# Scattering the expert results to token order during the experts, in place of gathering them at the end

**Profile.** How to read it: one execution, slowest core, us unless ns; L and a number is a source line. 1 busy time by engine, 2 the same in 40 slices (tenths; PEclk the granted TensorE clock), 3 DMA queues, 4 the chain that set the end, 5 groups by cost and what they waited for, 6 DMA issues and landing times.

```text
span 1264.2 us, 16350 instructions
## 1 busy us (share of the span) xinstructions
PE 1119.3 (89%) x6436; PEld 668.2 (53%) x6436; DVE 802.2 (63%) x1411; ACT 589.1 (47%) x887; POOL 164.0 (13%) x163
## 2 busy tenths in 40 slices
PE   3548989789889767999999997999999999999993
PEld 2325455455454233444444444777777787785441
DVE  4577888987988954332441223777767766763765
ACT  3745674874777654430220213555555555552210
POOL 0000010001000000000057600000000000000775
PEclk8669899889899897999999998999999999999997
DMA  8150140035005126750035533999999999994776
GB/s 326 50 182 17 34 150 17 34 118 202 14 1 170 47 62 162 245 230 1 1 134 208 194 100 117 290 312 300 276 328 313 288 270 285 271 245 149 215 229 214
DMA packets 181388, 215.03 MB, mean 170 GB/s; under 512 B 90816, under 2 KB 126272, under 8 KB 180800
## 3 DMA queue, kind: packets, MB, share of 16 engines
q1 hardware_dynamic: 171072, 180.43, 47.7%
q0 software_dynamic: 10240, 33.56, 8.1%
HBM read 125.62 MB, written 67.37 MB: 153 GB/s over the span
## 4 chain that ended last, share of the span: by engine, by line
PE 50%; DMA 4%; DVE 2%; POOL 2%; issue 1%; ACT 1%; DVEq 0%; POOLq 0%
PE banks L1361 20%; PE banks L1316 13%; PE banks L1373 10%; PE banks L1340 7%; DMA rows_mem<-expert_rows,small_u 3%; POOL rows_mem L678 2%; DVE X L1920 1%; DMA expert_rows<-arena 1%; PE banks L1297 0%; DVE arena L1883 0%; ACT X L928 0%; DVE arena L1851 0%; DVE arena L1727 0%; DVEq L1922 0%; DVE X L1859 0%
## 5 line engine op out<-in xcount | busy, mean ns | idle before, releaser
L1361 PE MATMUL banks<-rows_mem,arena 128*128 128x256 f16 (+1 forms) x2304 | 259.2, 274 | 6.6 <-DVE arena L1883 5.7
L1361 PEld LDWEIGHTS banks<-rows_mem,arena 128*128 128x128 f16 (+1 forms) x2304 | 235.5, 107 | 32.8 <-issue 7.3
L1316 PE MATMUL banks<-rowsT_mem,arena 128*128 128x512 f16 x924 | 205.2, 383 | 8.1 <-DVE arena L1745 6.0
L1316 PEld LDWEIGHTS banks<-rowsT_mem,arena 128*128 128x128 f16 x924 | 90.8, 99 | 120.1 <-DVE arena L1745 6.8
L678 POOL DMA_INDIRECT rows_mem<-expert_rows,small_u x64 | 70.8, 1106 | 463.0 <-DMA expert_rows<-arena 443.8
L1373 PE MATMUL banks<-arena 128*128 128x512 f16 (+1 forms) x576 | 129.7, 379 | 0.4 <-DVE arena L1903 0.4
L1340 PE MATMUL banks<-arena 128*128 128x512 f16 x528 | 114.8, 379 | 0.8 <-DVE arena L1854 0.8
L958 ACT ACTIVATE arena<-banks 128x512 f32<-128x512 f32 x44 | 26.2, 595 | 178.1 <-PE banks L1316 178.1
L1851 DVE SCALAR_TENSOR_TENSOR arena<-banks,arena 128x512 f32<-128x512 f32 x44 | 30.4, 691 | 96.9 <-ACT arena L958 95.8
L1373 PEld LDWEIGHTS banks<-arena 128*128 128x128 f16 (+1 forms) x576 | 56.2, 98 | 61.9 <-issue 0.8
L990 ACT ACTIVATE arena<-banks 128x256 f32<-128x256 f32 (+1 forms) x96 | 36.8, 384 | 108.0 <-PE banks L1361 106.1
(11 more groups left out here) (200 smaller groups left out, 1557.5 us busy)
## 6 DMA issues: line engine op xcount, KB each, us to landing
dispatched_rows<-arena SPq DMA_DIRECT2D x4, 4096.0 KB, 15.5
expert_rows<-arena SPq DMA_DIRECT2D x32, 512.0 KB, 5.6
rows_mem<-in_L_ffn_w_gate_dram SPq DMA_DIRECT2D x16, 704.0 KB, 6.2
rows_mem<-in_L_ffn_w_up_dram SPq DMA_DIRECT2D x16, 704.0 KB, 7.8
arena<-in_L_ffn_w_gate_dram SPq DMA_DIRECT2D x16, 704.0 KB, 5.4
arena<-in_L_ffn_w_up_dram SPq DMA_DIRECT2D x16, 704.0 KB, 7.1
shared_pairs<-arena SPq DMA_DIRECT2D x3, 2816.0 KB, 24.0
rows_mem<-in_L_ffn_w_down_dram SPq DMA_DIRECT2D x16, 512.0 KB, 4.5
```

Of the source, the lines that this page charges most:

```text
L1316: last = pe.matmul(bank[gate_bank(b, c) + w], wt[:, wp, j, c * P:(c + 1) * P], XRT[:, b, xp, j, :], start=(n == 0 and j == 0), stop=(n == ...
L1361: last = pe.matmul(bank[2 + c][0:fn, w * CAP:(w + 1) * CAP], wt[:, wp, j, f0:f0 + fn], erT[s][:, xp, j, :], start=(n == 0 and j == 0), sto ...
```

**Starting point.**

- time, median of 3 runs: 1264.64 us (1264.01 to 1264.87)
- time of the profiled execution: 1266.05 us
- its span on the core: 1264.2 us
- TensorE (PE) busy: 1119.3 us, 89%
- VectorE (DVE) busy: 802.2 us, 63%
- ScalarE (ACT) busy: 589.1 us, 47%
- GpSimd (POOL) busy: 164.0 us, 13%
- moved by DMA: 215.03 MB
- PE busy from 760 to 1000 us, during the experts: 233.4 of 240 us
- mean DMA share in that stretch: 0.98
- POOL gathers from `expert_rows`: 64, from issue to landing 4.0 us (median)

**Reference program.**

```python
E, K, F, FS, CAP = 32, 4, 352, 1408, 256
w_topk, sel = jax.lax.top_k(softmax(x @ w_router), K)
order = jnp.argsort(sel.reshape(-1))
pos = jnp.arange(T * K) - starts[sorted_e]
valid = pos < CAP
buf = zeros((E, CAP + 1, H)).at[sorted_e, where(valid, pos, CAP)].set(x[order // K])[:, :CAP]
g = einsum('ech,ehf->ecf', buf, w_gate)
u = einsum('ech,ehf->ecf', buf, w_up)
y = einsum('ecf,efh->ech', silu(g) * u, w_down)
wv = w_topk.reshape(-1)[order] * valid
out = zeros((T, H)).at[tok].add(y[sorted_e, minimum(pos, CAP - 1)] * wv[:, None])
sh = silu(x @ sw_gate) * (x @ sw_up) @ sw_down
out = out + sigmoid(x @ w_shared_gate) * sh
return inp + out
```

**Patch.** The results of an expert are no longer stored in slot order and gathered at the end. Each result tile is scattered by POOL, right after VectorE's copy, to its place in token order (`choice_rows`: row tile, choice, row). For that POOL needs a table that says for every slot which choice fills it: SyncE's queue first stores a default table in DRAM, POOL scatters the number of each choice to its slot with 64 indirect transfers, and loads the table back as 128 x 64 words. There are four result buffers in place of two. SyncE's queue fills the choice rows with zeros early in the kernel (16 MB), since choices beyond an expert's 256 rows are never written. At the end it loads four choices of a row tile at once with a plain transfer of 1 MB, four tiles ahead, and VectorE adds from there.

```diff
@@ -84,7 +84,7 @@
 NP = len(SHARED_PIECES)
 FCH = [(0, 128), (128, 128), (256, 96)]
 SLOTS = E * CAP
-NGR = 11
+NGR = 4
 MAGIC = 12582912.0
 TAB = 3 * P + E + 1 + NT * TOPK + 1
 TINY = 1e-6
...
@@ -100,7 +100,8 @@
     dispatched = nc.dram_tensor("dispatched_rows", [SLOTS + NT * P * TOPK, 2 * D], F16, kind="Internal").ap()
     normed_rows = nc.dram_tensor("normed_rows", [NT * P, 2 * D], F16, kind="Internal").ap()
     shared_pairs = [nc.dram_tensor(f"shared_pairs{w}", [P, 2 * DC * FS], F16, kind="Internal").ap() for w in range(3)]
-    expert_out = nc.dram_tensor("expert_rows", [SLOTS, D], F32, kind="Internal").ap()
+    choice_out = nc.dram_tensor("choice_rows", [NT * P * TOPK + SLOTS, D], F32, kind="Internal").ap()
+    slot_choice = nc.dram_tensor("slot_choices", [SLOTS + NT * P * TOPK, 1], U32, kind="Internal").ap()
 
     with ExitStack() as stack:
         def sb(name, shape, dt):
...
@@ -426,9 +432,9 @@
         erT = [rows_mem[:, 4352 + 1024 * s:5376 + 1024 * s].bitcast(F16).rearrange("p (a j t) -> p a j t", a=2, j=DC) for s in range(2)]
         esilu = part(15104, 768).rearrange("p (j t) -> p j t", j=3)
         eh = [part(15872 + 768 * s, 768).bitcast(F16).rearrange("p (a j t) -> p a j t", a=2, j=3) for s in range(2)]
-        ey = [part(17408 + 1024 * s, 1024).rearrange("p (c h) -> p c h", c=2) for s in range(2)]
-
-        grow = [rows_mem[:, 512 * s:512 * (s + 1)] for s in range(NGR)]
+        ey = [part(at, 1024).rearrange("p (c h) -> p c h", c=2) for at in (17408, 18432, 13056, 14080)]
+
+        grow = [rows_mem[:, TOPK * D * s:TOPK * D * (s + 1)].rearrange("p (k c) -> p k c", k=TOPK) for s in range(NGR)]
         hS2 = part(5632, FSC * SEQ).bitcast(F16).rearrange("p (a j t) -> p a j t", a=2, j=FSC)
         siluS2 = part(11264, 1536).rearrange("p (s c) -> p s c", s=3)
 
...
@@ -483,6 +489,11 @@
                 sp.dma_start(dispatched[n * rows:(n + 1) * rows, :].rearrange("(n p) c -> p n c", p=P),
                              zero.bitcast(F16).unsqueeze(1).to_broadcast([P, rows // P, 2 * D])).then_inc(rows_cleared, 16)
 
+            def clear_choices(n):
+                rows = NT * P * TOPK // BATCH
+                sp.dma_start(choice_out[n * rows:(n + 1) * rows, :].rearrange("(n p) c -> p n c", p=P),
+                             zero.unsqueeze(1).to_broadcast([P, rows // P, D])).then_inc(rows_cleared, 16)
+
             def inputs_a():
                 for b in range(1, BATCH):
                     sp.wait_ge(q_intT, 12 * b - 4)
...
@@ -505,6 +516,10 @@
                 for b in range(BATCH):
                     wait(sp, c_proj, 2 * b)
                     sp.dma_start(ctT, ctxT[b].rearrange("(k p) n -> p k n", p=P)).then_inc(ctxT_in, 16)
+                    if b == 0:
+                        sp.wait_ge(zeroed, 1)
+                    for n in ((0,), (1,), (2, 3), ())[b]:
+                        clear_choices(n)
                     yield
 
             def load_rowsT(b):
...
@@ -523,7 +538,7 @@
                 yield
 
             def weights_s():
-                sp.wait_ge(rows_cleared, 16 * BATCH)
+                sp.wait_ge(rows_cleared, 2 * 16 * BATCH)
                 sp.wait_ge(a_used, BATCH)
                 for n, (src, c0, cn) in enumerate(SHARED_PIECES):
                     wait(sp, sw_lo, n - 2)
...
@@ -557,15 +572,14 @@
                 sp.dma_start_transpose(erT[s].rearrange("p a j t -> p (a j) t"),
                                        dispatched[e * CAP:(e + 1) * CAP, :]).then_inc(er_in[s], 16)
 
-            def store_expert(e, s):
-                wait(sp, e_y, 2 * e + 4)
-                sp.dma_start(expert_out[e * CAP:(e + 1) * CAP, :].rearrange("(c p) h -> p c h", p=P), ey[s]).then_inc(y_out[s], 16)
-
             sp.wait_ge(sw_lo, NP)
             for w in range(3):
                 sp.dma_start(shared_pairs[w], sw16[w].rearrange("p a n -> p (a n)")).then_inc(pairs_kept, 16)
             sp.wait_ge(scattered, 16 * NT * TOPK)
             load_gate_up(0, 0)
+            sp.wait_ge(choices_ready, 1)
+            sp.dma_start(slot_choice[0:SLOTS, :].rearrange("(c p) a -> p (c a)", p=P), slot_at,
+                         allow_slow_non_contiguous=True).then_inc(slots_empty, 16)
             load_rows(0, 0)
             load_rows(1, 1)
             load_down(0, 0)
...
@@ -590,9 +604,7 @@
 
             def two_experts(i):
                 expert_dma(2 * i + 1, 1, False)
-                store_expert(2 * i, 0)
                 expert_dma(2 * i + 2, 0, False)
-                store_expert(2 * i + 1, 1)
 
             for i in range(0, 2 * DC):
                 two_experts(i)
...
@@ -603,19 +615,29 @@
                 two_experts(i)
             expert_dma(E - 3, 1, True)
             early = 2 * (2 * EG + ED)
-            store_expert(E - 4, 0)
-            store_expert(E - 3, 1)
             sp.wait_ge(dn_lo, 2 * E)
             sp.dma_start(down_back[:, 0:early], shared_pairs[2][:, 0:early]).then_inc(pairs_back[1], 16)
-            store_expert(E - 2, 0)
             sp.wait_ge(e_down, 2 * E)
             sp.dma_start(down_back[:, early:], shared_pairs[2][:, early:]).then_inc(pairs_back[1], 16)
-            store_expert(E - 1, 1)
-            for T in range(NT):
+            def load_choices(T):
+                sp.dma_start(grow[T % NGR], choice_out[TOPK * P * T:TOPK * P * (T + 1), :].rearrange("(k p) c -> p k c", p=P)
+                             ).then_inc(back_in[T % NGR], 16)
+
+            def store_rows(T):
                 sp.wait_ge(combined, TOPK * (T + 1))
                 if T >= TPB * EARLY:
                     sp.wait_ge(s_added, T + TPB + 1)
                 sp.dma_start(out[T // TPB, (T % TPB) * P:(T % TPB + 1) * P, :], xtile(T)).then_inc(final_out, 16)
+
+            for s in range(4):
+                sp.wait_ge(y_out[s], 8 * E)
+            for T in range(NGR):
+                load_choices(T)
+            for T in range(NT):
+                if T + NGR < NT:
+                    sp.wait_ge(combined, TOPK * (T + 1))
+                    load_choices(T + NGR)
+                store_rows(T)
             sp.wait_ge(final_out, 16 * NT)
 
 
...
@@ -661,25 +683,28 @@
 
             pool.wait_ge(r_index, 1)
             pool.wait_ge(rows_back, 16)
-            pool.wait_ge(rows_cleared, 16 * BATCH)
+            pool.wait_ge(rows_cleared, 2 * 16 * BATCH)
             for T in range(NT):
                 for k in range(TOPK):
                     c = T * TOPK + k
                     pool.indirect_dma_start(
                         out=dispatched, out_offset=bass.IndirectOffsetOnAxis(ap=scatter_at[:, c:c + 1], axis=0),
                         in_=XR[:, T, :], in_offset=None).then_inc(scattered, 16)
-            pool.wait_ge(y_out[0], 16 * (E // 2) + 16)
-            pool.wait_ge(y_out[1], 16 * (E // 2) + 16)
-            for T in range(NT):
-                for k in range(TOPK):
-                    c = T * TOPK + k
-                    if c >= NGR:
-                        pool.wait_ge(combined, c - NGR + 1)
+            pool.wait_ge(slots_empty, 16)
+            for c in range(NT * TOPK):
+                pool.indirect_dma_start(
+                    out=slot_choice, out_offset=bass.IndirectOffsetOnAxis(ap=scatter_at[:, c:c + 1], axis=0),
+                    in_=own_choice[:, c:c + 1], in_offset=None).then_inc(slots_filled, 16)
+            pool.wait_ge(slots_filled, 16 * NT * TOPK)
+            pool.dma_start(slot_at, slot_choice[0:SLOTS, :].rearrange("(c p) a -> p (c a)", p=P),
+                           allow_slow_non_contiguous=True).then_inc(slots_in, 16)
+            pool.wait_ge(slots_in, 16)
+            for e in range(E):
+                for t in range(2):
+                    pool.wait_ge(e_y, 2 * e + t + 3)
                     pool.indirect_dma_start(
-                        out=grow[c % NGR], out_offset=None, in_=expert_out,
-                        in_offset=bass.IndirectOffsetOnAxis(ap=gather_at[:, c:c + 1], axis=0)).then_inc(gathered[c % NGR], 16)
-
-
+                        out=choice_out, out_offset=bass.IndirectOffsetOnAxis(ap=slot_at[:, 2 * e + t:2 * e + t + 1], axis=0),
+                        in_=ey[e % 4][:, t, :], in_offset=None).then_inc(y_out[e % 4], 16)
 
 
         @block.scalar
...
@@ -1755,9 +1778,13 @@
             dve.wait_ge(const_in, 16)
             dve.tensor_copy(tri16[:, :], tri)
             dve.tensor_copy(ones16[:, :], ones).then_inc(ones_ready, 1)
+            dve.tensor_scalar(choice_w.rearrange("p (t k) -> p t k", k=TOPK), spare, float(SLOTS), None, ALU.subtract)
+            dve.tensor_copy(slot_at.rearrange("p (t k) -> p t k", k=TOPK), spare)
+            dve.drain()
+            dve.tensor_copy(own_choice, choice_w).then_inc(choices_ready, 1)
             picked, mask = rt16[0:4], rt16[4]
             scan = [rt16[5], rt16[6]]
-            pos, ok, dest, low, trash, t0, kept_w = rcol
+            pos, ok, dest, _, _, t0, kept_w = rcol
 
             def route_shift():
                 dve.wait_ge(r_exp, 2)
```

(30 more changed lines are left out.)

**Effect.** New time over old: 1.0244, so slower.

The change makes the kernel slower: 1296.22 us (median of 4 runs, 1286.82 to 1302.23) against 1264.51 us before; the ratio is 1.0244, 95% interval 1.0176 to 1.0313. The runs of the new kernel spread over 15 us, those of before over less than 1 us. The profile after is of the longest run, 1302.23 us with a span of 1300.4 us, so the losses read from it are at the upper end.

What follows compares the result with a forecast made beforehand. It took the last stretch, where results are collected, and the experts' start, where the slot table must be ready, as decisive: 1264.6 - 15 (last stretch) + 23 (one buffer stall), zero fill about 0, gives 1272 us, range 1248 to 1300.

Steps and rivals of the forecast that it cites:

- the direction: Whole kernel: chances given as faster 0.42, same 0.05, slower 0.53.
- The gain of the last stretch: Collecting results at the end: plain loads replace the wait on gathers, ending at 1248 to 1250 us, a gain of 15 us.
- TensorE was to set the end: End of kernel: loads done about 1230, TensorE's last matmul 1244.8, then 0.75 us for the last add and 2.5 for the store.
- POOL was to be ready to scatter results near 867 us: Start of the experts: POOL begins near 725, builds and loads the table, and frees expert 0's buffer near 873.
- The table's store: Before the slot scatters: POOL waits for the element-wise store, taken as 20 us with no row pricing it.
- the scatters: POOL, after the table's store: 64 small scatters at 0.98 us and a gap of 0.3, 82 us.
- the load: POOL, after the slot scatters: loading 8192 separate words, between perhaps 15 and 62 us, taken as 40.
- The experts' pace: Expert loop: experts come every 11.5 us from 796.1, so VectorE wants expert 0's buffer for expert 4 near 850.
- the loss of about 23 us as a single stall: Early experts: VectorE waits once, from near 850 to near 873, for expert 0's buffer; the stall reaches TensorE.
- The zero fill of 16 MB: Early in the kernel: four times 15.5 us where DMA is mostly idle, costing about 0.

**Why the prediction was right about the direction and 24 us too low.**

**Main cause.** The 64 slot scatters of 4-byte rows, by which POOL builds the table, cost more than the better last stretch gives. With them left out the changed kernel took 1256.7 us, 0.9929 of before; with them, and results written to the same places in slot order, 1292.7 us. They work in two ways. They slow the loads beside them while the first experts need their rows: between 800 and 850 us the loads of these rows landed 21.4 us after issue in place of 9.2 (medians), and added alone to the kernel before, the table cost 24 us (1289.7 us), with slot rows of 512 bytes in place of 4 only 7.5 us (1273.4 us). And they keep POOL from the results up to about 870 us: in the changed kernel with slot rows of 512 bytes, which disturb the loads little, VectorE then waited 25.4 us for a result buffer. In the changed kernel's profile, of its longest run, the first way leads: TensorE waited 30.5 us for input rows, VectorE only 2.3 us for a buffer, as starved experts ask for their buffers later. How the two share the loss differs from run to run: with the same slot traffic and results at places in slot order a run of 1293.2 us had 23.4 us and 14.1 us of them.

**The direction and the range held.** Slower was the likelier case (0.53), and 1296.2 us lies inside 1248 to 1300 us, near its upper end. The likeliest time, 1272 us, was 24 us too low. The direction came out with some luck, as the loss that made it was mostly another than the one that was named.

**The gain of the last stretch, forecast as 15 us, was 14.1.** From the last expert's down matmuls to the end the kernel took 111.1 us before and 97.0 us after. One step of it missed: TensorE was to set the end, but VectorE did. TensorE's last matmul ended at 1294.1 us (1265.44 + 28.65) and VectorE's row of adds at 1297.9 us, some 3 us later than one add behind TensorE would have been.

**POOL was to be ready to scatter results near 867 us and was at 869.7, by errors that cancel.** The table's store took 25.9 us to land, not 20; the scatters ran 89.4 us, not 82; their last landing, left out of the sum, held POOL for 14.3 us more; and the load, from issue to the first result scatter, took 12.1 us, not 40. The experts' pace was taken as 11.5 us and was 11.75 before, as the last expert follows the one ahead of it by 4.4 us; for the fifth expert that is 1 us.

**The step that failed is the loss of about 23 us as a single stall, VectorE's wait until POOL has emptied the first expert's result buffer.** That wait was real but was 2.3 us in the changed kernel's profile; with slot rows of 512 bytes, where the loads were left nearly in peace, it was 25.4 us, close to the forecast. In its place came a loss that the sum had no term for: the small scatters slow the loads that share the DMA engines. Between 800 and 850 us these moved 150 GB/s in place of 304 at the same busy share. The prediction priced the scatters as POOL's time alone, 82 us beside the path. In the profiled run the experts lost 50.3 us, of which TensorE's waits for rows are 30.5 and matmuls at a lower granted clock some 12; with the medians the loss is about 46 us (31.7 net and 14.1 gained).

**The zero fill of 16 MB was to cost about 0, and did.** The first expert started at 778.6 us, 776.9 before, and at 776.4 in the kernel without slot scatters, which has the fill too.

**Open.** Why the table costs 36 us or more in the changed kernel and 24 in the kernel before was settled only in part: the wait for the buffer comes on top there, but in the profiles the experts had fallen behind by different amounts (30 and 7 us at the fourth expert) before any result was scattered. The kernel with results in slot order, whose slot traffic is that of the changed kernel, had lost 8 us there. This and the wide spread of the runs suggest that chance has a part in it. How a 4-byte write holds up the transfers beside it wasn't measured, nor whether it is the size of a slot row or its distance from the next, which the run with 512 bytes changed together.

**What to carry to other kernels.**

A transfer that POOL issues in the background is not free because its bytes are few: ask what else is in the DMA queues while it runs, and look at GB/s beside the busy share, as a busy share that stays at 1.06 while the rate halves is the mark of it. An index table that every later transfer needs is a serial chain of its own (store, 64 scatters, landing, load: 727 to 870 us here), and the number of buffers behind it has to cover that chain, not the usual time of a transfer. When two waits overlap, removing the visible one shows the other: with the small rows gone, the buffers bound.

**What the runs showed of the hardware that was not expected.**

The small scatters hardly show as work of their own. Packets of each queue between 800 and 860 us (packets, MB, share of 16 engines), before and after:

```profile
q1 hardware_dynamic: 19959, 18.08, 106.3%
```

```profile
q1 hardware_dynamic: 11632, 9.82, 101.5%
q0 software_dynamic: 1120, 0.02, 1.7%
```

POOL's queue (q0) holds the engines for 1.7% of the time, yet SyncE's queue (q1) needs 101.5% for 9.82 MB where it moved 18.08 MB in 106.3%: the profile puts the cost of the 4-byte writes down to the packets beside them. The page "DMA: Bandwidth & Descriptors" of the Trainium skill, section "Issuing engines are not separate DMA queues", says that transfers from any issuing engine end on the same 16 engines and interleave; the rows agree, as far as one queue's writes slow the other's packets.

Storing 8192 separate words took 25.9 us where the words lay side by side in DRAM and 17.8 us where they lay 512 bytes apart. Loading them back through POOL's queue landed in 11.9 us where they lay side by side and in 23.7 us where they lay 512 bytes apart, each in one profile with other loads beside it.

POOL's time for one indirect transfer of 128 rows did not depend on their size: a median of 0.96 us for rows of 4 bytes, of 512 bytes and of 2 KB, with 0.30 us between two.
